# Last expert layer on the two column halves of TensorE's array

## The edit

Each matmul of the last layer becomes two: one with the first 64 tokens as the stationary operand, into partitions 0 to 63 of `y_ps`, one with the other 64, into partitions 64 to 127. Both take the same 128 x 128 block of weights as the moving operand. The semaphore is still raised once for every block.

```diff
                     for c in range(KC):
-                        mm = pe.matmul(y_ps[p], feat_mid[p][:, c, f, :], wb[4 + f][:, c, :],
-                                       start=(f == 0 and c == 0), stop=(f == 1 and c == KC - 1))
+                        for o in range(0, TS, TS // 2):
+                            mm = pe.matmul(y_ps[p][o:o + TS // 2], feat_mid[p][:, c, f, o:o + TS // 2],
+                                           wb[4 + f][:, c, :],
+                                           start=(f == 0 and c == 0), stop=(f == 1 and c == KC - 1))
                     mm.then_inc(s["half_used"], 1)
```

## The computation

```
xt = x.reshape(-1, H)                       # 3744 tokens, H = 128
topw, sel = top_k(xt @ gate_w.T, 2)
for i in range(8):
    h1 = kan_linear(xt, b1, s1, c1)         # 128 -> 256
    h2 = kan_linear(xt, b2, s2, c2)         # 128 -> 256
    ey = kan_linear(h1 * h2, b3, s3, c3)    # 256 -> 128
    out += gate_i[:, None] * ey
# kan_linear: silu(x) @ base.T + sum over 8 bases of basis(x) @ (spline * scaler).T
```

## The kernel as it stood

| what | value |
|---|---|
| time, median of 2 | 1089.99 us (1087.44 to 1092.55) |
| span of the profiled execution | 1083.1 us |
| TensorE busy, records | 985.3 us (91%), 8138 |
| weight loads busy | 955.8 us (88%), 8138 |
| VectorE busy | 959.6 us (89%) |
| ScalarE busy | 835.6 us (77%) |
| last layer's matmuls (L903) | 2376 records, 280.4 us, mean 278 ns |
| first layers' matmuls (L891) | 4752 records, 543.3 us, mean 276 ns |
| gate matmuls (L405, 8 moving columns) | 64 records, mean 262 ns |
| chain that ended last, by line | L891 48%, L903 24% |

### One profiled run, no edit

How to read it: one execution, slowest core, us unless ns; L and a number is a source line. 1 busy time by engine, 2 the same in 40 slices (tenths; PEclk the granted TensorE clock), 3 DMA queues, 4 the chain that set the end, 5 groups by cost and what they waited for, 6 DMA issues and landing times.

```text
span 1083.1 us, 27057 instructions
## 1 busy us (share of the span) xinstructions
PE 985.3 (91%) x8138; PEld 955.8 (88%) x8138; DVE 959.6 (89%) x1213; ACT 835.6 (77%) x1813; POOL 306.5 (28%) x259
## 2 busy tenths in 40 slices
PE   5897888517899999999999999999999999999994
PEld 4776777416899999999999999999999999999993
DVE  3686677654999999999999999999999999999974
ACT  1121221107999999999999999999999999999962
POOL 4347777560021112121121112111121112111233
PEclk8797787557999999999999999999999999999998
DMA  9777778646110000100010666300010000100000
GB/s 330 269 275 275 262 272 293 230 155 208 49 16 10 10 10 10 15 10 10 10 15 10 184 207 205 102 10 10 10 15 10 10 10 10 14 10 10 7 9 7
DMA packets 57075, 96.95 MB, mean 90 GB/s; under 512 B 9240, under 2 KB 38136, under 8 KB 57048
## 3 DMA queue, kind: packets, MB, share of 16 engines
q1 hardware_dynamic: 42296, 88.20, 24.1%
q0 software_dynamic: 14752, 8.44, 5.7%
HBM read 269.43 MB, written 35.97 MB: 282 GB/s over the span
## 4 chain that ended last, share of the span: by engine, by line
PE 76%; POOL 10%; issue 6%; DVE 5%; ACT 2%; DMA 1%; SPq 0%; POOLq 0%; DVEq 0%; ACTq 0%
PE bank L891 48%; PE bank L903 24%; POOL routed L545 6%; PE bank L335 1%; DVE xn L600 1%; PE bank L323 1%; POOL y L507 1%; PE bank L321 1%; POOL hb L523 1%; PE bank L880 1%; DVE feat_mid L1262 1%; POOL rstd L530 1%; POOL rstd L514 1%; DVE wst L311 0%; ACT dist_mid L957 0%
## 5 line engine op out<-in xcount | busy, mean ns | idle before, releaser
L891 PE MATMUL bank<-feat_in,wb 128*128 128x128 f32 x4752 | 543.3, 276 | 2.8 <-DVE feat_in L1229 2.8
L891 PEld LDWEIGHTS bank<-feat_in,wb 128*128 128x128 f32 x4752 | 537.8, 193 | 3.1 <-DVE feat_in L1229 3.1
L903 PE MATMUL bank<-wb,feat_mid 128*128 128x128 f32 x2376 | 280.4, 278 | 12.3 <-DVE feat_mid L1262 12.3
L903 PEld LDWEIGHTS bank<-wb,feat_mid 128*128 128x128 f32 x2376 | 274.5, 194 | 13.0 <-DVE feat_mid L1262 13.0
L1083 POOL DMA_INDIRECT out<-ye,tag x66 | 123.0, 1864 | 500.7 <-ACT ye L1011 469.6
L957 ACT ACTIVATE dist_mid<-u_mid 128x256 f32<-128x256 f32 x528 | 168.3, 404 | 1.5 <-DVE u_mid L1237 1.5
L1254 DVE TENSOR_TENSOR a_mid<-a_mid,m_mid 128x2048 f32<-128x2048 f32 x66 | 150.6, 2282 | 4.7 <-ACT a_mid L1002 4.7
L1262 DVE SCALAR_TENSOR_TENSOR feat_mid<-a_mid,z_mid 128x2048 f32<-128x2048 f32 x66 | 150.8, 2285 | 0.1
L1256 DVE SCALAR_TENSOR_TENSOR z_mid<-z_mid,m_mid 128x2048 f32<-128x2048 f32 x66 | 150.8, 2285 | 0.0
L1002 ACT ACTIVATE a_mid<-m_mid 128x2048 f32<-128x2048 f32 x66 | 125.6, 1903 | 3.6 <-DVE m_mid L1248 3.6
L1004 ACT ACTIVATE z_mid<-m_mid 128x2048 f32<-128x2048 f32 x66 | 125.5, 1902 | 0.0
(11 more groups left out here) (121 smaller groups left out, 788.8 us busy)
## 6 DMA issues: line engine op xcount, KB each, us to landing
wb<-w_scaled SPq DMA_DIRECT2D x396, 512.0 KB
wst<-wraw SPq DMA_DIRECT2D x48, 576.0 KB, 7.4
wb<-wbase SPq DMA_DIRECT2D x396, 64.0 KB
w_scaled<-wst SPq DMA_DIRECT2D x48, 512.0 KB, 5.8
xr<-routed SPq DMA_DIRECT2D x66, 64.0 KB, 1.8
xs<-x SPq DMA_DIRECT2D x8, 250.0 KB, 5.2
out<-h SPq DMA_DIRECT2D x8, 234.0 KB
tag<-routed POOLq DMA_DIRECT2D x66, 1.0 KB, 2.0
```

The costliest lines, as they stand in the source:

```text
L891: mm = pe.matmul(hid_ps[p][k // 2][:, k % 2, :], wb[k][:, c, :], feat_in[p][:, c, :], start=(c == 0), stop=(c == KC - 1))
L903: mm = pe.matmul(y_ps[p], feat_mid[p][:, c, f, :], wb[4 + f][:, c, :], start=(f == 0 and c == 0), stop=(f == 1 and c == KC - 1))
```

## A guess before measuring

TensorE was taken to set the expert stage's pace, with at most about 1% to gain before another engine binds. 1090 + 12 (starts) + 11 (shape switches) = 1113 us, range 1088 to 1358.

## Measured

New time over old: 1.0122, so slower.

The kernel with the change took 1102.13 us (2 runs, 1101.57 to 1102.70) against 1089.99 us before: the ratio is 1.0122, with a 95% interval from 1.0078 to 1.0166. It is slower by about 12 us, within 2%, and beyond its own uncertainty.

The account below looks back on a forecast made before the run.

Parts of the forecast that it names:

- likeliest case: Last layer: both column halves stream at the same time; 1090 us plus 12 for starts and 11 for shape switches, 1113 us.
- changes of shape: Expert stage: switching the shape of the array in use costs 84 ns, twice in each of 66 tiles, 11 us.
- balance of load and streaming: Last-layer record: 128 columns stream in about 107 ns, a full load takes about as much, both overlap; halving loads saves nothing.
- halves stream together: Last layer: whether the two column halves stream at the same time; likeliest they do, a pair taking about 107 ns plus starts.
- serial case: Last layer: halves stream one after the other, 36 more records of 112 ns a tile add 266 us, about 1350 us.
- partial overlap: Last layer: second half's load drawn ahead only past one matmul, about 1.7 us a tile, near 1204 us.
- The starts: Last layer: each pair pays two starts of about 5 ns in place of one; 5 ns x 36 x 66 = 12 us.

## Looking back

### Why the prediction was right, and where its sum was not

The time, 1102.13 us after 1089.99 (ratio 1.0122, interval 1.0078 to 1.0166), lies in the predicted range of 1088 to 1358 us, 11 us below the 1113 us of its likeliest case. A range 270 us wide, kept open for halves that stream one after the other, would have held almost any outcome, so the range alone says little for the reasoning. The most likely verdict by its chances, slower by over 2% (0.56), did not come; within 2% had 0.40. The likeliest case added 12 us for starting the added records and 11 us for changes of shape; the runs show -5.5 and +22 us, so that the forecast came near is in part luck: the two errors partly cancelled.

**The main cause.** TensorE sets the pace of the expert stage, and in each of 66 tiles the change makes the array change its shape twice, from 128 x 128 to 128 x 64 (half of its columns) and back. At each change the next weight load is not drawn ahead under the matmuls in flight: it starts 0.07 to 0.08 us ahead of their end instead of 0.26 to 0.27. Into the half shape this costs 0.14 us, back 0.19 us, 0.33 us a tile or 22 us in all; working in the half shape gives 5.5 us of it back, and a tile grew from 12.17 to 12.42 us. With the transpose of the tokens, a full-shape matmul, moved from ahead of the last layer to its middle there are two more changes of shape in each tile and no other work: a tile took 12.73 us. With no change of shape left, all work of the stage being done in halves, a tile took 12.02 us, less than the 12.17 before, and the kernel 0.9907 times the time before (0.9874 to 0.9940).

**The balance of load and streaming: right, with a small gain missed.** The prediction read from 468-column and 8-column matmuls that a record of 128 columns is held by about 107 ns of streaming, that the load of a full array takes about as much and is hidden behind it, and that halved loads therefore save nothing. With the second 64 tokens left out of 17 of the last layer's 18 features, its 38 records took the same 4.08 us as 72: the number of loads does not set the pace, which leaves the streaming. But a full record goes at 111.7 ns and a pair of halves, or a half alone, at 109.4: the half shape gives 2.3 ns back. That a half loads only half of the columns, and a full load only just fits behind the streaming, would explain it; this was not tried by itself, and the cause of the 2.3 ns stays open.

**Whether the halves stream together: right.** This was the step on which the range hung, with serial streaming at about 1350 us. With both halves put on the same column half and all else equal the kernel took 1347.64 us, and the last layer 7.79 us a tile instead of 4.08. The serial case was priced well, and it is not what the change does. This is the overlap that the Trainium skill describes in "TensorEngine Tiling (Array Packing)", Key Properties: different tiles can load and multiply in parallel; the trace agrees, with 72 half records in 4.08 us where 36 full ones took 4.02. The partial overlap, 1204 us, did not happen either; the 1.7 us a tile behind it were worked out from no row.

**The starts: wrong.** The step that added 5 ns for each added record, 12 us in all, has no counterpart in the runs. It took the 112 - 107 ns of a full record for a price of starting, and charged it twice for a pair; the 107 ns came from the lower end of the 0.40 to 0.45 us read for 468 columns. The second record of a pair adds nothing: the last layer takes 4.08 us with it and without it. Splitting one of the last layer's two blocks of weights instead of both left the tile no shorter (12.47 against 12.42 us). In place of a price there is a gain, 2.3 x 36 = 83 ns a tile or 5.5 us in all, and it belongs to the half shape and not to the number of records.

**The changes of shape: right mechanism, half the size.** They were priced at 84 ns each, 11 us, from 64-row matmuls among 128-row ones. They measured 0.14 and 0.19 us, 22 us for all tiles. 22 - 5.5 = 16.5 us is what the tiles show (0.25 x 66). The traces of the two kernels, whose expert stages start within 0.4 us of each other (244.24 and 244.61 us), differ by 17.9 us. The medians differ by 12 us, with an interval of about 8.5 to 18 us (0.78% to 1.66%); the end of the part ahead of the expert stage moves by some 8 us from trace to trace, and repeated runs of the kernel before by as much. The same section of the Trainium skill says that a change of tiling mode, not of tile alone, drains TensorE; the late loads in this trace, 0.19 us behind their usual place, agree.

### What to carry to other kernels

Where matmuls of a tiling shape stand among matmuls of another, count the changes of shape before the added instructions: here one pair of changes cost 0.33 us, and splitting 36 records into pairs cost nothing. If splitting is worth anything, keep the whole loop in one shape, transposes too. By these runs an f32 matmul of 128 columns is held by its streaming, and two column halves shorten it by no more than 2% (109.4 against 111.7 ns). That they pay more where half of the array would else stand idle is to be expected from the free second half, and was not tried.

### What the runs showed of the hardware that was not expected

- Leaving the second half of nearly every pair out changed nothing (4.08 us for the last layer with 38 records and with 72), so the second column half costs nothing once the first is streaming.
- A lone full-shape transpose between two half-shape streams took 0.26 us of the chain instead of 0.11. The way back to the full shape cost 0.15 us there and 0.19 us ahead of the first layers, the way into the half shape 0.14 us.
- Half-shape work throughout was faster than the kernel before: 12.02 us a tile against 12.17, although the transpose had grown from one record to four (0.22 us for 0.11). VectorE was then busy for all 200 us of the stretch read, so little more can come from TensorE.
- The part ahead of the expert stage ended at about 244 us in three traces and at 252 to 253 us in four, in kernels that differ only behind it. Why is open.
